# Small matmuls of a spectral attention and feed-forward layer put into row groups and column groups

## The edit

`odd_a` and `odd_b` become partitions 0 to 18 and 32 to 50 of one tile, and `gro` gets a second copy at partitions 32 to 50, which ScalarE writes. The matmul with `odd_b` moves from the fourth down step to right behind the one with `odd_a`, into the same down bank as before. In qmean and attout the second half goes to output partitions from 32 on of its own bank, and the loop over the halves becomes the inner one.

```diff
-    odd_a = E(nc.sbuf_tensor("odd_a", [19, 1024], BF16))
-    odd_b = E(nc.sbuf_tensor("odd_b", [19, 1024], BF16))
-    gro = E(nc.sbuf_tensor("gro", [19, 1024], BF16))
+    odd = E(nc.sbuf_tensor("odd", [51, 1024], BF16))
+    odd_a, odd_b = odd[0:19, :], odd[32:51, :]
+    gro2 = E(nc.sbuf_tensor("gro2", [51, 1024], BF16))
+    gro, gro_b = gro2[0:19, :], gro2[32:51, :]
...
             elif k == "qmean":
                 b = s[1]
                 e.wait_ge(V.sem, V.at(("means", b)))
+
+                ws = [free(e, s, h) for h in range(2)]
+                for c in range(8):
+                    for h in range(2):
+                        e.matmul(bank[ws[h]][32 * h:32 * h + 2, :], means[:, c, :], wq[:, c, h * 512:(h + 1) * 512],
+                                 start=(c == 0), stop=False)
                 for h in range(2):
-                    w = free(e, s, h)
-                    for c in range(8):
-                        e.matmul(bank[w][0:2, :], means[:, c, :], wq[:, c, h * 512:(h + 1) * 512], start=(c == 0), stop=False)
-                    m = e.matmul(bank[w][0:2, :], row0[0:1, 128:130], brow[0:1, 0, h * 512:(h + 1) * 512],
-                                 start=False, stop=True)
+                    m = e.matmul(bank[ws[h]][32 * h:32 * h + 2, :], row0[0:1, 128:130],
+                                 brow[0:1, 0, h * 512:(h + 1) * 512], start=False, stop=True)
                 m.then_inc(T.sem, T.tick(s))
...
-                        if j == 3 and h == 0 and i % 2 == 1:
-                            a = half * 4 + 2 * g + i // 2
-                            e.matmul(bank[w][:, :], odd_b[:, a * 128:(a + 1) * 128], gro[:, dh * 512:(dh + 1) * 512],
-                                     start=False, stop=False)
...
-                    e.matmul(bank[w][:, :], odd_a[:, a * 128:(a + 1) * 128], gro[:, dh * 512:(dh + 1) * 512],
-                             start=False, stop=True).then_inc(T.sem, T.tick((s, i)))
+
+                    m = e.matmul(bank[w][:, :], odd_a[:, a * 128:(a + 1) * 128], gro[:, dh * 512:(dh + 1) * 512],
+                                 start=False, stop=True)
+                    e.matmul(bank[bk(("down",) + s[1:] + (0,), 2 * i + 1)][:, :], odd_b[:, a * 128:(a + 1) * 128],
+                             gro_b[:, dh * 512:(dh + 1) * 512], start=False, stop=False)
+                    m.then_inc(T.sem, T.tick((s, i)))
...
             elif k == "attout":
                 b = s[1]
                 e.wait_ge(V.sem, V.at(("time", b, 7, 2)))
+                ws = [free(e, s, h) for h in range(2)]
+                for c in range(8):
+                    for h in range(2):
+                        e.matmul(bank[ws[h]][32 * h:32 * h + 19, :], glh[:, c, :], wo[:, c, h * 512:(h + 1) * 512],
+                                 start=(c == 0), stop=False)
...
             elif k == "attout":
                 e.wait_ge(T.sem, T.at(s))
                 for h in range(2):
-                    m = e.copy(gro[:, h * 512:(h + 1) * 512], bank[bk(s, h)][0:19, :])
+                    e.copy(gro[:, h * 512:(h + 1) * 512], bank[bk(s, h)][32 * h:32 * h + 19, :])
+                    m = e.copy(gro_b[:, h * 512:(h + 1) * 512], bank[bk(s, h)][32 * h:32 * h + 19, :])
                 m.then_inc(A.sem, A.tick(s))
```

More of the change, by code:

```diff
@@ L481, in _ @@
                     for out, src_ in ((ident_f[:], c_identf), (alt_t[:], c_alt), (mask_t[:], c_mask),
-                                      (row0[:], c_row0), (odd_a[16:19, :], c_ends[0]), (odd_b[16:19, :], c_ends[1])):
-                        e.dma_start(out=out, in_=src_).then_inc(C["const"].sem, C["const"].tick(("const", out.tensor.name)))
+                                      (row0[:], c_row0), (odd[16:19, :], c_ends[0]), (odd[48:51, :], c_ends[1])):
+                        e.dma_start(out=out, in_=src_).then_inc(C["const"].sem, C["const"].tick(("const", C["const"].n)))
                     C["const"].tab["all"] = C["const"].n
@@ L862, in _ @@
                 e.wait_ge(V.sem, V.at(("time", b, 7, 2)))
-                for h in range(2):
[L864 to L868, removed]
+                ws = [free(e, s, h) for h in range(2)]
[3 more added lines that the diff above has]
+                                 start=(c == 0), stop=False)
+                for h in range(2):
+                    m = e.matmul(bank[ws[h]][32 * h:32 * h + 19, :], row0[0:1, 130:149],
+                                 bo_t[0:1, h * 512:(h + 1) * 512], start=False, stop=True)
                 m.then_inc(T.sem, T.tick(s))
@@ L1183, in _ @@
                 for h in range(2):
-                    m = e.copy(qm[:, h * 512:(h + 1) * 512], bank[bk(s, h)][0:2, :])
+                    m = e.copy(qm[:, h * 512:(h + 1) * 512], bank[bk(s, h)][32 * h:32 * h + 2, :])
                 m.then_inc(A.sem, A.tick(s))
```

## The computation

```python
xn = _layernorm(x)
x = x + attn(xn) + ffn(xn)

def attn(query):                                   # 16 heads of 64
    q, k, v = proj(query, Wq, bq), proj(query, Wk, bk), proj(query, Wv, bv)
    q_freq, k_freq, v_freq = (rfft(a, axis=2) for a in (q, k, v))
    idx = top_k(abs(q_freq).mean(-1), 64)          # 64 frequencies a head
    attn = softmax((q_freq[idx].real * k_freq[idx].real).sum(-1) / 8)
    out_freq = broadcast(q_freq.mean(axis=2))      # every frequency: q's mean
    out_freq[idx] = attn * v_freq[idx].real
    return irfft(out_freq, n=2048) @ Wo + bo

def ffn(x):                                        # hidden 3072, integer weights / 127
    return (silu(x @ wg.T) * (x @ wu.T)) @ wd.T
```

## Baseline

| | |
|---|---|
| time, median of 3 runs | 2776.82 us |
| the profiled execution's own time | 2781.43 us |
| its span, slowest core | 2779.9 us |
| spans of the 8 cores | 2760.8 to 2779.9 us |
| TensorE matmul busy | 2693.6 us (97%) |
| TensorE weight load busy (overlaps) | 1220.8 us (44%) |
| VectorE, ScalarE, GpSimd busy | 944.6, 627.1, 232.5 us |
| granted TensorE clock of the cores | 0.998 to 0.999 |
| chain that ended last | TensorE 91%, DMA 5%, VectorE 2% |

### One profiled run, no edit

One profiled execution on the slowest core, in us unless ns is written; L12 is line 12 of the kernel. 1 busy time (PEld: TensorE's weight loads), 2 busy tenths in 40 slices (PEclk: granted clock), 3 DMA queues, 4 the chain that ended last, 5 costly groups with the idle time before them and its releaser, 6 DMA issues.

```text
span 2779.9 us, 37309 instructions; the slowest of 8 cores (2760.8 to 2779.9 us)
## 1 busy us (share of the span) xinstructions
PE 2693.6 (97%) x13264; PEld 1220.8 (44%) x13264; DVE 944.6 (34%) x1561; ACT 627.1 (23%) x1012; POOL 232.5 (8%) x485
## 2 busy tenths in 40 slices
PE   2999999999999999999999999999999999999999
PEld 1444443444444444444444444444444444444443
DVE  6363212332436222233343712223243452212112
ACT  5332300222142220022113232012212423101100
POOL 3002100220000210011000010001000011000000
PEclk9999999999999999999999999999999999999999
DMA  6869765676543755566561262553455134362245
GB/s 170 126 101 159 154 160 165 159 165 206 165 108 73 187 160 156 189 174 178 186 155 59 66 208 96 183 175 133 163 174 138 39 137 143 129 214 84 70 145 171
DMA packets 129561, 404.87 MB, mean 146 GB/s; under 512 B 15579, under 2 KB 15708, under 8 KB 128422
## 3 DMA queue, kind: packets, MB, share of 16 engines
q1 hardware_dynamic: 76622, 244.50, 26.9%
q0 software_dynamic: 25680, 100.29, 18.9%
q10 hardware_dynamic: 27080, 57.69, 5.9%
HBM read 412.25 MB, written 67.12 MB: 172 GB/s over the span
## 4 chain that ended last, share of the span: by engine, by line
PE 91%; DMA 5%; DVE 2%; issue 1%; ACT 0%; POOL 0%; DVEq 0%; POOLq 0%; SPq 0%; ACTq 0%
PE bank L766 45%; PE bank L783 22%; PE bank L721 8%; PE bank L799 4%; PE bank L690 4%; DMA wd_t<-wd_s 3%; PE bank L825 2%; DMA xf<-wp 1%; PE bank L677 1%; PE bank L801 1%; PE bank L787 1%; PE bank L704 1%; PE bank L866 1%; PE bank L735 1%; PE bank L858 0%
## 5 line engine op out<-in xcount | busy, mean ns | idle before, releaser
L766 PE MATMUL bank<-xnT,gu_t 128*128 128x512 bf16 x6144 | 1347.0, 379 | 0.0
L766 PEld LDWEIGHTS bank<-xnT,gu_t 128*128 128x128 bf16 x6144 | 595.6, 98 | 710.4 <-issue 6.2
L783 PE MATMUL bank<-wd_t,hreg 128*128 128x512 bf16 x3072 | 692.3, 380 | 11.3 <-DMA wd_t<-wd_s 10.9
L1076 DVE TENSOR_TENSOR hreg<-silu_t,bank 128x512 bf16<-128x512 bf16 x384 | 260.7, 685 | 887.4 <-PE bank L766 641.8
L1200 ACT ACTIVATE silu_t<-bank 128x512 bf16<-128x512 f32 x384 | 222.5, 593 | 1014.5 <-PE bank L766 1007.2
L783 PEld LDWEIGHTS bank<-wd_t,hreg 128*128 128x128 bf16 x3072 | 289.8, 98 | 367.3 <-issue 44.2
L1084 DVE TENSOR_TENSOR stg<-stg,bank 128x512 f32<-128x512 f32 x128 | 82.2, 684 | 522.1 <-PE bank L801 522.1
L721 PE MATMUL bank<-wqet,hreg 128*128 128x512 bf16 x1024 | 226.9, 379 | 1.0 <-issue 1.0
L721 PEld LDWEIGHTS bank<-wqet,hreg 128*128 128x128 bf16 x1024 | 98.4, 98 | 115.6 <-issue 3.3
L1132 ACT ACTIVATE xf<-stg,sm 128x1024 bf16<-128x1024 f32 x64 | 79.4, 1241 | 280.6 <-POOL sm L580 280.6
L690 PE MATMUL bank<-gu_t,xf 128*128 128x512 bf16 x512 | 116.1, 382 | 6.3 <-DVE sm L930 6.1
(11 more groups left out here) (149 smaller groups left out, 1198.9 us busy)
## 6 DMA issues: line engine op xcount, KB each, us to landing
wd_t<-wd_s SPq DMA_DIRECT2D x192, 512.0 KB, 4.5
gu_t<-gu_s SPq DMA_DIRECT2D x120, 512.0 KB, 4.3
gu_t<-gu POOLq DMA_DIRECT2D x72, 512.0 KB, 7.0
stg<-x SPq DMA_DIRECT2D x64, 512.0 KB, 5.0
stg<-x SPq DMA_DIRECT2D x128, 256.0 KB, 5.2
out<-stg ACTq DMA_DIRECT2D x128, 256.0 KB, 5.8
xf<-wp_s POOLq DMA_DIRECT2D x20, 768.0 KB, 5.6
gu_s<-gu_t ACTq DMA_DIRECT2D x24, 512.0 KB, 4.6
```

Of the source, the lines that this page charges most:

```text
L766: m = e.matmul(bank[w][:, :], gus[place][:, i, c, :], xnT[:, c, half * 1024 + tq * 512:half * 1024 + tq * 512 + 512], start=(c == 0), stop ...
L783: m = e.matmul(bank[w][:, :], hT[:, 4 * j + h, t * 128:(t + 1) * 128], wds[place][:, h, :], start=(j == 0 and h == 0), stop=(j == 5 and h ...
L1076: e.tensor_mul(hT[:, hc, tq * 512:(tq + 1) * 512], silu[tq % 2], bank[bk(s, 1)][:, :]).then_inc(V.sem, V.tick(s))
```

## Forecast, written ahead of the run

The prediction took TensorE to bound the kernel. Odd pairs (24 us) and overlapping column halves (17 us) sum to 41 us, less 3 us for weight tile waits: 2738 us, range 2726 to 2764.

## Measured

Faster: a run takes 1.5% less time than it did.

The changed kernel takes 2736.05 us against 2776.19 us of the kernel before, medians of 4 runs each. The ratio is 0.9847, 95% interval 0.9832 to 0.9862: 38 to 47 us less.

What follows compares the result with a forecast made beforehand.

Steps and rivals of the forecast that it cites:

- Bound by TensorE, hence gain at the end: Whole kernel: TensorE is busy 2693.6 of 2779.9 us, so each microsecond its changed matmuls give up comes off the end.
- one stream and a weight load: about 0.46: Down product: two adjacent odd matmuls in different row groups cost about 0.46 instead of 0.84 us; 64 pairs save 24 us.
- 3 us for down steps that would wait more for their weight tiles: Down product: it already waits 10.9 us in 9 places and would ask for tiles sooner, so 3 us of gain return.
- the changed matmuls stand in TensorE's stream without a wait: TensorE's stream: no wait at the changed matmuls, so time saved there counts unless the next weight tile is late.
- Its own row of the small output product: Timeline before the change, cited for two halves of 2.13 us, 364.92 to 369.18; overlapping 8 such halves saves 17 us.
- 2738 us: Whole kernel: the forecast time, after a summed gain of 41 us less 3 us for weight tile waits.
- the gain of 41 us summed before the allowance: Whole kernel: 24 us from the odd pairs plus 17 us from column halves, before 3 us return as waits.
- A time of 2762 us, if nothing overlapped: Whole kernel: only changeovers are spared, gaining 64 x 0.20 us plus little else, about 2762 us; no separate chance given.
- a move between column groups cost a changeover: Column halves: each move costs 0.20 us, 128 matmuls lose 26 us, odd pairs gain nothing: 2802 us; no separate chance given.

## Looking back

### Why the prediction was right, and which terms were off

**The main cause is that small matmuls now run at the same time in different parts of the array, and that they share the changeovers of it.** In the profile, the two odd matmuls of a pair (19 rows each, with `odd_a` and with `odd_b`) start within 0.01 us of each other, and eight full matmuls with the pair take 2.15 us, as eight with one odd matmul did before. The 64 matmuls with `odd_b` so cost nothing: 64 x 0.42 = 27 us. The small output product goes from 4.26 to 2.14 us, and q's mean gains as much; with 4 of each that is 8 x 2.12 = 17 us. Together that is 44 us on the engine that sets the end; the time fell by 40 us, from 2775.56 to 2735.58 (interval 38 to 47).

**Both conditions are needed, and each brings about half for the pairs.** With the pair adjacent but in the same row group (inputs of both from partition 0), the kernel took 2747.94 us: the 12.4 us over the full change are the overlap; in the trace a pair then costs 0.20 to 0.22 us more. With `odd_b` in its own row group (from partition 32) but its matmul back among the full ones of the down product, it took 2762.30 us: another 14.4 us, 0.22 a pair, which is about the changeover, the 0.20 us that a lone 19-row matmul pays between full ones beyond its stream of 0.216 us. The Trainium skill, "TensorEngine Tiling (Array Packing)", Key Properties, states that changing the tiling mode, and not just the tile, drains TensorE, and that different tiles can load weights and multiply in parallel. The traces agree: 0.42 us for a lone 19-row matmul, 0.42 for a pair in two row groups.

**The columns gain by overlap, hardly by order alone.** With the halves alternating in one column group (both outputs from partition 0), a small product took 4.07 us, so sharing the changeover of the bias matmuls gives 0.19 us of 2.12, and overlap the rest. That kernel took 2752.94 us. With the halves in two column groups but one after the other, a small product took 3.01 us, 1.25 of the 2.12.

**Bound by TensorE, hence gain at the end: right.** All waits of TensorE together, averaged over the cores, were 73.5 us before and 73.6 us after. What the matmuls gave up came off the end.

**Terms that were mis-sized.** The prediction priced a pair at "one stream and a weight load: about 0.46". Beside the 0.42 of a single one that leaves 0.04 us for the second weight load, which no run shows: that load takes 0.09 us and lies beside the first, starting 0.01 us after it. The pair costs 0.42, and this makes 64 x 0.04 = 2.6 us. The prediction allowed 3 us for down steps that would wait more for their weight tiles, from one core's 10.9 us. That core was the worst of eight (0 to 10.9 us, mean 3.1), and after the change the mean is 1.7: nothing came back there. It also said that the changed matmuls stand in TensorE's stream without a wait. Its own row of the small output product shows one, 0.61 us, or 2.4 us in four sequences, and it grew: that product now needs both of its banks free before its first matmul, and waits 4.4 us for VectorE's copy out of the second bank instead of 2.4 us for ScalarE's out of the first. That is 2 us more. The three errors, -2.6, -3 and +2 us of time, partly cancel, so it is in part luck that 2738 us lies so near to 2735.58; the gain of 41 us summed before the allowance compares with 44 on the engine.

**The forecasts of failure did not come.** A time of 2762 us, if nothing overlapped, is not what was measured, though the price was about right: taking away the overlap of the pairs cost 12.4 us and that of the column groups 17.4, together an estimate of 2765 us. Nor does a move between column groups cost a changeover: in the alternating products each group keeps its pace, 16 matmuls in 1.90 us.

### What to carry to other kernels

A matmul with few rows between full ones costs its stream and a changeover, here 0.42 us for 512 columns in place of 0.216. Put such matmuls next to each other in different row groups (here they also write different banks; one bank was not tried), and a second one is free; standing next to each other alone gave half the gain, the row group alone none. For products with few output rows, give the halves different column groups and alternate them (without alternating, 1.25 of the 2.12 us came), and check what the earlier need for both banks makes the first matmul wait for.

### What the runs showed that was not expected

In this kernel TensorE starts a matmul ahead of earlier ones when its part of the array is idle, but only a little. With eight matmuls of one column group ahead of eight of another, the second group's first started at 365.085 us beside the fifth of the first group (365.079), while three earlier ones had still to start. So halves in sequence overlapped in four of eight matmuls, and the product took 3.01 us, against 2.14 us alternating and 4.07 us in one column group. The changed kernel itself shows the same: the first matmul of q's mean for partitions from 32 on starts at 144.65 us, while two matmuls of the product of one column ahead of it start at 144.70 and 144.75, and the other half's first at 144.81. Again three earlier ones had still to start. So the instructions stand strictly in the order of the steps, but their starts do not all keep to it.

The second weight load and matmul of a pair cost nothing that can be read: after the pair the next full matmul starts 0.32 us later (380.85 to 381.17), as it did after a single one (385.67 to 385.99 before the change).
